# A selective scan with attention and experts beside it: rows used directly behind the scans, side work behind them, and step inputs made in states 12 to 14 in two buffers

## The edit

On VectorE the order within a slot changes: `inputs(b, k, n + 1, 0)` comes directly behind the first scan and ahead of side part 0, and `outputs` ahead of side part 1. For images 1 to 3 the three step inputs of the next direction move from the last slot of a direction (n = 15) to slots 12, 13 and 14, one each, between the second and the third scan. So that these can be written while the old ones are still read, `dtu` and `tmp` become `work[0]` and `work[1]`, which take the roles of step input and scratch in turn. The scratch that starts the next image's sum is then free only in slot 15 of direction 3, and its three copies on ScalarE, which stood in slots 12 to 14, all stand there.

```diff
-        dtu = sb("dtu", [P, CT, L])
+        work = [sb(f"work_{i}", [P, CT, L]) for i in range(2)]
...
-        tmp = sb("tmp", [P, CT, L])
...
+        def step_buf(k):
+            return work[k % 2]
+        def scratch(k):
+            return work[1 - k % 2]
+        def rest_of(k):
+            return step_buf(k)[:, CT - 1, :]
...
             def start_sum(b, j):
                 act.wait_ge(u_ready, b * CT + (j + 1))
-                act.activation(tmp[:, j, :], u[:, j, :], ACT.Copy, scale=dsum[:, j:j + 1]).then_inc(acc_init, 1)
+                act.wait_ge(*emptied(("b", b - 1, K - 1, N - 1, len(columns(b - 1)) - 1)))
+                act.activation(scratch(0)[:, j, :], u[:, j, :], ACT.Copy, scale=dsum[:, j:j + 1]).then_inc(acc_init, 1)
...
-                if k == K - 1 and n - (DT_N + CT + 1) in range(CT) and after:
-                    start_sum(b + 1, n - (DT_N + CT + 1))
+                if k == K - 1 and n == N - 1 and after:
+                    for j in range(CT):
+                        start_sum(b + 1, j)
...
             def step_input(b, k, j):
...
-                dve.tensor_tensor(dtu[:, j, :], dt[:, k % 2, j, :], u[:, j, :], ALU.mult).then_inc(dtu_done, 1)
+                if k == TURN:
+                    dve.wait_ge(u_turn, b * (2 * CT) + 2 * CT)
+                if k == GN_K + 1 and b + 1 < NB:
+                    dve.wait_ge(*emptied(("sums", b + 1, 1)))
+                if j == CT - 1:
+                    dve.wait_ge(split_step, (b * K + k + 1) * SPLIT_STEPS)
+                dve.tensor_tensor(step_buf(k)[:, j, :], dt[:, k % 2, j, :], u[:, j, :], ALU.mult).then_inc(dtu_done, 1)
...
                 scan(b, k, n, 0)
                 if more and k == K - 1 and n == 0:
                     shift(b + 1)
-                if after and last:
+                if after and last and not b:
                     step_input(*after, 0)
-                side(0)
                 if not last:
                     inputs(b, k, n + 1, 0)
+                side(0)
                 scan(b, k, n, 1)
-                if after and last:
+                if after and last and not b:
                     step_input(*after, 1)
...
-                side(1)
                 first, new_rows = is_int(b, 0), rows_at(b, k, n)
...
+                if after and b and n - INPUT_N in range(CT):
+                    step_input(*after, n - INPUT_N)
                 outputs(b, k, n)
+                side(1)
                 scan(b, k, n, 2)
                 if not last:
                     inputs(b, k, n + 1, 2 if first else 1)
                 elif after:
-                    step_input(*after, 2)
+                    if not b:
+                        step_input(*after, 2)
                     for s in range(len(columns(after[0]))):
                         inputs(*after, 0, s)
```

More of the change, by code:

```diff
@@ L107, in build @@
         BLOCKS = [(j, o) for j in range(CT) for o in range(CT) if abs(j - o) <= 1]
-        gm_w = tmp[:, 0, 0:len(BLOCKS) * P].rearrange("p (g n) -> p g n", n=P)
-        rest = tmp[:, 2, :]
+        gm_w = work[1][:, 0, 0:len(BLOCKS) * P].rearrange("p (g n) -> p g n", n=P)
         vv = spare[:].rearrange("p t l -> p (t l)").rearrange("p (s c) -> p s c", c=C)
@@ L204, in build @@
         SUM_PE = 2
-        ROW_N, DT_N, SUM_N, FOLD_N = 6, 8, 4, 2
+        ROW_N, DT_N, SUM_N, FOLD_N, INPUT_N = 6, 8, 4, 2, 12
         GN_K = 2
@@ L522, in total @@
                 if k == 0 and n == 0 and b:
-                    pool.tensor_tensor(tmp[:, j, :], tmp[:, j, :], h[:, j, :], ALU.add).then_inc(acc_done, count)
+                    pool.tensor_tensor(scratch(k)[:, j, :], scratch(k)[:, j, :], h[:, j, :], ALU.add).then_inc(acc_done, count)
                     return
@@ L527, in total @@
                 if k == TURN and n == 0:
-                    pool.tensor_tensor(tmp[:, j, :].rearrange("p (w h) -> p w h", h=HH), turned_rows(acc[:, j, :]),
+                    pool.tensor_tensor(scratch(k)[:, j, :].rearrange("p (w h) -> p w h", h=HH), turned_rows(acc[:, j, :]),
                                        h[:, j, :].rearrange("p (w h) -> p w h", h=HH), ALU.add).then_inc(acc_done, count)
                     return
-                so_far = tmp if n == 1 and (k == TURN or k == 0 and b) else acc
+                so_far = scratch(k) if n == 1 and (k == TURN or k == 0 and b) else acc
                 pool.tensor_tensor(acc[:, j, :], so_far[:, j, :], h[:, j, :], ALU.add).then_inc(acc_done, count)
@@ L632, in split_middle @@
                     act.wait_ge(*emptied(("rows", b, k, NH - 1)))
-                act.activation(bcs[MID:, k % 2, :], rest[MID:, :], ACT.Copy).then_inc(split_step, 1)
+                act.activation(bcs[MID:, k % 2, :], rest_of(k)[MID:, :], ACT.Copy).then_inc(split_step, 1)
             def split_last(b, k):
                 act.wait_ge(split_step, (b * K + k) * SPLIT_STEPS + 4)
-                act.activation(bcs[LOW:, k % 2, :], rest[LOW:, :], ACT.Copy).then_inc(split_step, 1)
+                act.activation(bcs[LOW:, k % 2, :], rest_of(k)[LOW:, :], ACT.Copy).then_inc(split_step, 1)
             def step_sizes(b, k, j, s, bank, count=1):
@@ L666, in turn_image @@
                 if i < CT:
-                    act.activation(tmp[:, j, :].rearrange("p (w h) -> p w h", h=HH), turned_rows(u[:, j, :]),
+                    act.activation(scratch(TURN - 1)[:, j, :].rearrange("p (w h) -> p w h", h=HH), turned_rows(u[:, j, :]),
                                    ACT.Copy).then_inc(u_turn, 1)
@@ L670, in turn_image @@
                     act.wait_ge(u_turn, t0 + (j + 1))
-                    act.activation(u[:, j, :], tmp[:, j, :], ACT.Copy).then_inc(u_turn, 1)
+                    act.activation(u[:, j, :], scratch(TURN - 1)[:, j, :], ACT.Copy).then_inc(u_turn, 1)
             def first_window(b, k, n):
@@ L815, in side @@
                         for s in range(NH):
-                            norm_squares(b, 0, tmp, s)
+                            norm_squares(b, 0, scratch(0), s)
                     if T_KV <= m < T_TILE:
@@ L974, in split_half @@
                 use = "rows", b, k, s
-                dve.tensor_tensor(rest[:, part], banks(bank_of(use)), bcs[:, k % 2, part], ALU.subtract
+                dve.tensor_tensor(rest_of(k)[:, part], banks(bank_of(use)), bcs[:, k % 2, part], ALU.subtract
                                   ).then_inc(emptied(use)[0], 1)
@@ L980, in split_first @@
                 dve.wait_ge(split_step, (b * K + k) * SPLIT_STEPS + 1)
-                dve.tensor_tensor(rest[:], xd[:], bcs[:, k % 2, :], ALU.subtract).then_inc(split_step, 1)
+                dve.tensor_tensor(rest_of(k), xd[:], bcs[:, k % 2, :], ALU.subtract).then_inc(split_step, 1)
             def split_rest(b, k):
                 dve.wait_ge(split_step, (b * K + k) * SPLIT_STEPS + 3)
-                dve.tensor_tensor(rest[LOW:, :], rest[LOW:, :], bcs[LOW:, k % 2, :], ALU.subtract).then_inc(split_step, 1)
+                dve.tensor_tensor(rest_of(k)[LOW:, :], rest_of(k)[LOW:, :], bcs[LOW:, k % 2, :], ALU.subtract).then_inc(split_step, 1)
             def step_input(b, k, j):
@@ L1001, in inputs @@
                 dve.wait_ge(*filled(("b", b, k, n, s)))
-                dve.tensor_tensor(dbu[:, n % 2, :, a:z], dtu[:, :, a:z], tiles(banks(RB)[:, 0:z - a], z - a), ALU.mult
+                dve.tensor_tensor(dbu[:, n % 2, :, a:z], step_buf(k)[:, :, a:z], tiles(banks(RB)[:, 0:z - a], z - a), ALU.mult
                                   ).then_inc(row_free, 1)
@@ L1474, in side @@
                     if m == T_NORM:
-                        norm_var(b * 3 + 1, tmp, 0)
+                        norm_var(b * 3 + 1, scratch(0), 0)
                     if 1 <= i + 1 < TT:
@@ L1500, in side @@
                     if m == T_NORM:
-                        norm_var(b * 3 + 1, tmp, 1)
+                        norm_var(b * 3 + 1, scratch(0), 1)
                     if m == T_TILE - 1:
```

## The program it belongs to

```python
def _selective_scan(u, dt, A, Bs, Cs):
    def step(h, inp):
        dtt, ut, bt, ct = inp
        dA = jnp.exp(dtt[..., None] * A)
        h = h * dA + (dtt * ut)[..., None] * bt[:, :, None, :]
        y = jnp.einsum('bkdn,bkn->bkd', h, ct)
        return (h, y)
...
xs = _cross_scan(x)                                   # 4 directions
x_dbl = jnp.einsum('bkdl,kcd->bkcl', xs, x_proj_weight)
dts, Bs, Cs = (x_dbl[:, :, :R], x_dbl[:, :, R:R + N], x_dbl[:, :, R + N:])
dts = jnp.einsum('bkrl,kdr->bkdl', dts, dt_projs_weight)
dt = jax.nn.softplus(dts + dt_projs_bias[None, :, :, None])
ys = _selective_scan(u, dt, A, Bs, Cs) + Ds.reshape(K, D)[None, :, :, None] * u
y = gelu(layernorm(_cross_merge(ys, H, W)) * ln_weight + ln_bias)
...
x = x + _L0_conv_ref(_gn(x), ...)
t = _to_tokens(x)
t = t + _L1_attn_ref(_ln_t(t), L1_attn_Wq, L1_attn_Wk, L1_attn_Wv)
t = t + _L1_ffn_ref(_ln_t(t), ...)                    # 4 experts, top 2, hidden 1536
```

## Where the time went without the edit

| what | value |
|---|---|
| median of 3 runs | 4279.69 us (4276.63 to 4279.96) |
| profiled execution, its own time | 4277.73 us |
| profiled execution, span | 4275.9 us |
| VectorE busy | 3215.1 us (75%), with nearly nothing in the last 6 of 40 slices |
| GpSimd busy | 3023.8 us (71%), likewise |
| TensorE matmuls busy | 3467.7 us (81%) |
| ScalarE busy | 2017.5 us (47%) |
| 768 scans (VectorE, line 1017) | 1756.5 us, 2287 ns each |
| 576 scan inputs (VectorE, line 1002) | 898.4 us, 1560 ns each |
| 48 step inputs (VectorE, line 993) | 1308 ns, the median of one |

### One profiled run, no edit

The page is one execution under the profiler, slowest core; times in us unless marked ns, Lnnn a source line. Parts: engine busy times, 40 slices in busy tenths (PEclk is TensorE's granted clock), DMA queues, the critical chain, the costliest instruction groups (busy, mean ns, idle before and its releaser), DMA issues.

```text
span 4275.9 us, 26856 instructions
## 1 busy us (share of the span) xinstructions
PE 3467.7 (81%) x9129; PEld 1617.1 (38%) x9240; DVE 3215.1 (75%) x2030; ACT 2017.5 (47%) x2105; POOL 3023.8 (71%) x1422
## 2 busy tenths in 40 slices
PE   5666666477998999487998997688999895899999
PEld 2222222145334334154343342363333332644443
DVE  5999999989888888989888889898888894100000
ACT  2434344354665657455655565455656553211111
POOL 3888788789888889798888898798889893000000
PEclk8777778778999999688999998798999997999999
DMA  2111111111232223112232232112222231012222
GB/s 81 54 44 50 44 44 60 50 35 57 99 102 94 94 97 104 59 40 79 97 108 82 98 114 84 45 62 80 94 99 98 94 106 36 23 52 74 74 76 72
DMA packets 79409, 316.22 MB, mean 74 GB/s; under 512 B 9245, under 2 KB 16285, under 8 KB 79273
## 3 DMA queue, kind: packets, MB, share of 16 engines
q1 hardware_dynamic: 79272, 314.51, 21.8%
HBM read 306.55 MB, written 7.93 MB: 74 GB/s over the span
## 4 chain that ended last, share of the span: by engine, by line
PE 36%; DVE 29%; ACT 16%; issue 10%; POOL 8%; DMA 0%; SPq 0%; DVEq 0%; POOLq 0%; another core or an unknown queue 0%; ACTq 0%
DVE h L1017 17%; PE ps L1521 12%; PE ps L1539 11%; ACT ps L653 6%; DVE dbu L1002 6%; POOL h L512 5%; POOL acc L533 3%; ACT L653 3%; PE ps L1253 3%; ACT hid L792 2%; PE ps L1385 2%; ACT L792 2%; PE ps L1417 2%; PE ps L1438 1%; DVE ps L1154 1%
## 5 line engine op out<-in xcount | busy, mean ns | idle before, releaser
L1017 DVE TENSOR_TENSOR_SCAN h<-ps,dbu 128x1024 f32<-128x1024 f32 x768 | 1756.5, 2287 | 198.2 <-ACT ps L653 151.9
L512 POOL TENSOR_TENSOR h<-h,cbc 128x1024 f32<-128x1024 f32 (+1 forms) x768 | 1522.1, 1987 | 441.9 <-DVE h L1017 440.0
L653 ACT ACTIVATE ps<-dt,ch 128x1024 f32<-128x1024 f32 x768 | 858.7, 1118 | 1427.3 <-DVE h L1017 1425.3
L533 POOL TENSOR_TENSOR acc<-acc,h 128x1024 f32<-128x1024 f32 x602 | 1425.7, 2381 | 103.3 <-DVE h L1029 71.4
L1539 PE MATMUL ps<-hid,ring 128*128 128x512 f32 x2304 | 1090.6, 614 | 5.4 <-issue 2.1
L1521 PE MATMUL ps<-xln,ring 128*128 128x512 f32 x2304 | 1044.8, 597 | 27.3 <-ACT dt L643 17.7
L1002 DVE TENSOR_TENSOR dbu<-dtu,ps 128x1536 f32<-128x1536 f32 (+2 forms) x576 | 898.4, 1560 | 118.8 <-PE ps L1350 107.6
L1539 PEld LDWEIGHTS ps<-hid,ring 128*128 128x128 f32 x2304 | 450.8, 197 | 544.1 <-issue 520.2
L1521 PEld LDWEIGHTS ps<-xln,ring 128*128 128x128 f32 x2304 | 438.9, 192 | 549.5 <-issue 517.1
L792 ACT ACTIVATE hid<-ps,b_sb 128x512 f32<-128x512 f32 x384 | 254.5, 685 | 447.0 <-PE ps L1521 445.2
L1385 PE MATMUL ps<-h,ident 128*128 128x512 f32 x512 | 351.9, 828 | 102.2 <-POOL h L512 102.2
(11 more groups left out here) (135 smaller groups left out, 2132.3 us busy)
## 6 DMA issues: line engine op xcount, KB each, us to landing
ring<-in_wpk SPq DMA_DIRECT2D x192, 768.0 KB, 4.2
cbc<-c_rows SPq DMA_DIRECT2D x256, 512.0 KB, 3.7
spare<-in_x SPq DMA_DIRECT2D x7, 1536.0 KB, 8.3
out<-x SPq DMA_DIRECT2D x4, 1536.0 KB, 7.5
ring<-qk_rows SPq DMA_DIRECT2D x4, 576.0 KB, 5.9
ring<-in_wqkv SPq DMA_DIRECT2D x4, 576.0 KB, 6.9
tmp<-in_gmat SPq DMA_DIRECT2D x4, 448.0 KB, 3.4
u<-in_x SPq DMA_DIRECT2D x1, 1536.0 KB, 8.1
```

Of the source, the lines that this page charges most:

```text
L512: pool.tensor_tensor(h[:, j, first:], h[:, j, first:], cbc[:, n % 2, first:], ALU.mult).then_inc(hc_done, 1)
L533: pool.tensor_tensor(acc[:, j, :], so_far[:, j, :], h[:, j, :], ALU.add).then_inc(acc_done, count)
L653: act.activation(banks(DA, 2), dt[:, k % 2, j, :], ACT.Exp, scale=nega[:, j, n + k * N:n + k * N + 1]).then_inc(da_done, 1)
L1017: dve.tensor_tensor_scan(rev(h[:, j, :], k), rev(banks(DA, 2), k), rev(dbu[:, n % 2, j, :], k), 0.0, ALU.mult, ALU.add).then_inc(scan_done, 1)
```

## A guess before measuring

In images 1 to 3 VectorE sets the pace, GpSimd close behind; only idle time can change. Gains of 7 us (step inputs), 12 (rows) and 4 (centrings), less 6 back, make 17 us less: 4263 us, between 4236 and 4290.

## Timing with the edit

Change in run time: +1.2%.

The changed kernel took 4326.15 us (median of 4 runs, 4325.14 to 4335.44) against 4279.22 us of the kernel before (now median of 4): ratio 1.0116, 95% interval [1.0101, 1.0132]. It is 46.9 us slower.

What follows compares the result with a forecast made beforehand.

Steps and rivals of the forecast that it cites:

- Rows first: Images 1 to 3: row bank no longer waits behind side work, TensorE gets it earlier; 12 us for rows, 4 for centrings.
- a sixth of VectorE's waits for B rows: Images 1 to 3: of VectorE's 72.1 us of waits for a B row, 12 us come off.
- The centrings: Three centrings, each waited for 1.37 us behind a scan: 1.4 us off each, 4 us in all.
- `outputs` ahead of the second side part: `outputs` may wait for its C row; with three copies in one slot holding a decay, 6 us back.
- Step inputs: At each of 11 changes of direction, moving them to slots 12 to 14 gains 0.6 us, about 7 us in all.
- The absorbed part: Slots 12 to 14: a later third scan hides idle pieces of about 0.5 us each, 1.6 of the 3.6 us.
- the 2.6 us out of the last slot: Last slot of a direction: two of three step inputs leave the path, 2.6 us; TensorE's 2.36 us row wait stays.
- The strongest way to the slower side: Slots 12 to 14 absorb nothing, costing 11 us, and `outputs` stalls in side slots: near 4292 us.

## Review

### Why the prediction was wrong

Forecast were 4263 us, 17 us less; measured were 4326.15 us, 46.9 us more. Two steps failed above all, both by taking a new order to be free of what it moves back. A slot here is one state of one direction; the side parts are VectorE's shares of the attention and expert work of the image before, placed between a slot's three scans.

**Rows first.** The next slot's scan input went ahead of the first side part. The forecast took 16 us off because TensorE would get its row bank earlier, by the length of the side work; the larger term in it, a sixth of VectorE's waits for B rows, was a guess without a measured number behind the sixth. (The row bank is the PSUM bank that takes B and C rows.) That is the step that failed, and it is the main cause of the outcome: VectorE's first side part now stands behind the next scan input, which waits for a B row, and TensorE and ScalarE wait for results of that side part. With this part alone put back at its place, and all else of the change kept, the kernel took 4295.66 us, 30.5 us less. With the old order in a single slot per image alone, state 8 of direction 1, it took 4300.06 us, 26.1 us less. There an expert's sums lie ready, and TensorE's own next instruction, the gate row (the next expert's gate weights, spread over the partitions), may not run before VectorE has read them. TensorE had put 5.31 us of expert matmuls ahead of the B row, so VectorE waited 3.00 us for the row without reading the sums, and TensorE then waited 5.62 us (0.85 before) for the reading. The slot went from 18.49 us to 24.05 us in images 2 and 3 and to 28.18 us in image 1. The forecast counted who waits for the row bank and not who waits for the side work. TensorE did get the bank sooner: its waits for the scan input ahead of a C row fell from 103.2 to 76.2 us (980 to 3560 us). But VectorE, now earlier at the row, waited 89.2 us for B rows in place of 72.1. The total of TensorE's waits for readings of expert sums rose from 28.6 to 61.7 us; with the first side part put back it was 47.4 us, the rest of the rise being the second side part's.

**The centrings.** A centring takes the mean off before a norm. The forecast gave 1.4 us for each of three, state 1 of direction 0 in three images, as the idle time ahead of one of them, 1.37 us, which the scan input would fill. These slots grew instead by 6.1 us over three images, and those of the second centring, state 3, by 6.7. In image 2 the 1.37 us of idle time did go from ahead of the first centring, but 1.02 us of waiting for the row took its place:

```profile
1773.63 1.75 DVE L1020 TENSOR_TENSOR dbu<-work,ps 128x1536 f32<-128x1536 f32 x1 [1.02 <-PE ps L1371]
1775.30 5.36 DVE L930 TENSOR_TENSOR x<-acc,ps 128x512 f32<-128x512 f32 x6
...
1792.50 3.42 DVE L939 TENSOR_TENSOR x<-x,ps 128x1536 f32<-128x1536 f32 x2 [3.41 <-ACT ps L596]
```

The centring ended 1.3 us later after the slot's start (10.3 us against 9.0). It heads a chain: ScalarE's squares, TensorE's mean, ScalarE's logarithm and exponential, VectorE's scaling at the end of the same slot. VectorE's wait for the end of the chain grew from 2.49 to 3.41 us, but that is not the order's doing: with the first side part put back it was 3.41 us too, with TensorE's mean at 5.33 us in place of 3.99, and the slots of the first centring still grew by 2.9 of the 6.1 us. The second centring shows the price cleanly. Its slot in image 2 had no wait ahead of the scan input before, and then one of 2.02 us, while TensorE ran 7.88 us of matmuls for the mean:

```profile
1793.10 1.75 DVE L1002 TENSOR_TENSOR dbu<-dtu,ps 128x1536 f32<-128x1536 f32 x1
...
1816.76 1.75 DVE L1020 TENSOR_TENSOR dbu<-work,ps 128x1536 f32<-128x1536 f32 x1 [2.02 <-remote]
```

With the first side part put back the three slots of the second centring were 1.6 us shorter in all than before the change, in place of 6.7 longer.

**`outputs` ahead of the second side part.** `outputs` is VectorE's share of the product with the C row. The forecast let it wait for that row and gave 6 us for this together with the three copies on ScalarE. It cost 17.5 us (4308.7 us with the second side part put back alone), by another mechanism for the most part: GpSimd, handed its input sooner, works at the same time as VectorE's short operations with two inputs in SBUF, and these end only when GpSimd's instruction ends. The gate's two comparisons went from 0.91 and 0.30 us to 1.97 and 2.32 us, and in direction 0, slot 2, the residual's last piece went from 0.68 to 2.50 us. That is 4.9 us per image, 14.7 of the 17.5. The Trainium skill, page "SBUF — State Buffer", section "Who interferes with whom", says that a VectorE instruction with two SBUF inputs contends with a GpSimd instruction that reads SBUF, that the shared port pair is an exclusive lock, and that issue order decides who blocks; these durations agree.

**Step inputs.** The forecast gained 0.6 us at each of 11 changes of direction, as 3.6 us in, 1.6 us of that absorbed, 2.6 us out, with TensorE's wait of 2.36 us unchanged. With nothing but this part of the change the kernel took 4279.02 us, ratio 0.9999 [0.9989, 1.0008]: the sum is zero within some 4 us, and not the 7 us forecast. The absorbed part was about right outside direction 0: slots 12 to 14 grew by 0.4 to 2.3 us in sum, against the 2.0 forecast, and by 2.4 to 3.6 us in direction 0. What failed is the 2.6 us out of the last slot, with the wait taken as fixed. With the two step inputs out of the way, VectorE's wait for rows at the end of direction 1 grew from 2.36 to 4.63 us, as TensorE's expert matmuls, not VectorE, set the end of that slot; its last slot stayed as long as before, that of direction 2 fell by 0.6 us at most, that of direction 3 by 1.7. The end of direction 0 was the exception, 5.6 us shorter in each image: there no expert matmuls run yet, and the step inputs, which took 2.66 and 1.92 us beside GpSimd's work in image 2, had made TensorE's next mean wait (4.25 us, then 2.16).

**The clock** stood in no term. In state 8 of direction 1 TensorE idled 5.62 us at the gate row in each of the three images, and this row's two matmuls took 2.07 us behind it, against 1.12 us behind 0.85 us of idle time before the change. In image 1 the granted clock was 0.50, the 1.2 GHz level, for the 11 us behind the wait; that makes the slot 4.1 us longer than in image 2. The Trainium skill, page "TensorE: Matmul & The Clock Gate", section "HAM oscillation — how this bites in real kernels", describes a wait inside a loop that brings the lower clock back in each round; this slot agrees, once per image. But the wait is not the whole account: with the order of both parts put back and 0.84 us of idle time, the slot of image 1 had a mean clock of 0.77 and took 21.83 us, and with this slot's order alone put back it took 16.85 us at 1.00 in image 2, against 18.49 us at 0.91 before the change. How much of the slot's growth of 20.8 us is clock and how much waiting is therefore not separated by these runs.

The strongest way to the slower side was named, but with the step inputs as its larger part (11 us) and a time of 4292 us. Its other part, `outputs` at the slots with side work, was the one of the two that was real; the larger cause was in neither.

### What to carry to other kernels

Before work B is put ahead of work A on an engine in strict order, look up three things for each slot: what B may wait for there, who waits for A, and whether what B waits for comes from the same engine that waits for A. If it does, as at the gate row, the first wait holds up the second. Put side work behind the main chain only in slots where nobody waits for it: here the old order in one slot of 64 gave back 26.1 of the 46.9 us. And a wait at a meeting point is no fixed price: VectorE made 2.6 us shorter waited 2.3 us longer for TensorE.

### What was not expected of the hardware

A VectorE comparison of 128x128 elements took 0.29 us with GpSimd idle (in the last image's gate), 0.91 us started beside the end of a GpSimd product, and 1.97 us started beside a GpSimd sum; the next one, 0.30 us by itself, took 2.32 us. Each ended about 0.15 us behind GpSimd's instruction, and the residual's piece of 128x512 elements 0.55 us behind it: in these cases a short operation with both inputs in SBUF cost about what was left of GpSimd's instruction. It works the other way too: in slot 12 of direction 1, image 2, which received a step input, GpSimd's two half products took 3.49 us instead of 2.59.

TensorE's idle time of 5.62 us at the gate row was the same in images 1 to 3, and the lower clock came right behind it each time. But over the 7.5 us from the gate row on the granted clock was 0.50 in image 1 and 0.67 in images 2 and 3. The slot was 4.1 us longer in image 1 for it (28.18 against 24.05 us). Why the clock came back sooner in one than in the other is not settled by these runs.
